# Routed attention computed for the 128 chosen queries of a router instead of for all 256 tokens

### What does this kernel compute?

```python
NQ, NK, H, DH = (128, 64, 8, 64)
q_logits = jnp.einsum('bnd,gd->bgn', x, w_qr)
q_top, q_idx = jax.lax.top_k(q_logits, NQ)
q_scores = jax.nn.sigmoid(q_top)[..., None]
queries = x[bidx, q_idx]
kv_logits = jnp.einsum('bnd,gd->bgn', x, w_kvr)
kv_top, kv_idx = jax.lax.top_k(kv_logits, NK)
kv_scores = jax.nn.sigmoid(kv_top)[:, :, None, :, None]
key_values = x[bidx, kv_idx]
q = jnp.einsum('bgnd,ged->bgne', queries, w_q)
kv = jnp.einsum('bgnd,ged->bgne', key_values, w_kv)
k, v = jnp.split(kv, 2, axis=-1)      # then split into 8 heads of 64
v = v * kv_scores
k = jnp.concatenate([nk, k], axis=-2) # one null key and value per head
v = jnp.concatenate([nv, v], axis=-2)
attn = jax.nn.softmax(jnp.einsum('bghid,bghjd->bghij', q, k) * DH ** (-0.5), axis=-1)
o = jnp.einsum('bghij,bghjd->bghid', attn, v)
o = o.transpose(0, 1, 3, 2, 4).reshape(b, g, NQ, H * DH)
o = jnp.einsum('bgne,gde->bgnd', o, w_out) * q_scores
summed = jnp.zeros_like(x).at[b2, flat_idx].add(flat_o)
counts = jnp.zeros((b, n), x.dtype).at[b2, flat_idx].add(1.0)[..., None]
return jnp.where(counts > 0, summed / jnp.clip(counts, 1e-05), null_token)
```

### Which lines change?

Only the 128 chosen queries of a router are carried through the stage. One-hot columns for the 128 queries, the 64 keys and the 64 keys times their score are multiplied with the tokens in one gather, 256 columns wide. Queries, scores, softmax, turned probabilities, heads and output then exist once a step, for 128 rows. The query columns, times their score, are turned by TensorE and kept; once a batch a product of them with the outputs of the four routers puts the rows back to their tokens (`scatter`), where a sum by VectorE stood. The own logit of a token comes from four small transposes, not from a diagonal product on GpSimd and a reduction on VectorE. Values and keys have a buffer for each router, and the null rows are written once, ahead of the steps. The steps are unrolled for all batches, and logits are made four steps ahead.

```diff
+        ranks = m.sb("ranks", [P, NQ])
+        Ls = m.sb("logits", [P, 2, 2, S])
+        rank = m.sb("rank", [P, G, TB, 2])
+        sg = m.sb("sigmoid", [P, 2, TB, 2])
+        sel = m.sb("sel", [P, 2, TB, COLS])
+        selq = m.sb("sel_scored", [P, G, TB, NQ])
+        selT = m.sb("sel_turned", [NQ, G, TB, P])
+        xs = m.sb("chosen", [D, 2, COLS])
...
+        def steps(step):
+            for b in range(-1, NB):
                 for g in range(G):
+                    step(b, g, STEPS - 1 - (b * G + g))
+        def has(b, g, k, more):
+            return k <= more and b * G + g + k >= 0
...
+                def scale(b, g):
+                    s, par = b * G + g, g % 2
+                    pool.wait_ge(routed, s + 1)
+                    pool.wait_ge(sg_ready, s + 1)
+                    pool.tensor_tensor(sel[:, par, :, S0:S0 + NK], sel[:, par, :, K0:K0 + NK],
+                                       sg[:, par, :, 1:2].to_broadcast([P, TB, NK]), ALU.mult)
+                    need(pool, selT_full, s - 3)
+                    pool.tensor_tensor(selq[:, g, :, :], sel[:, par, :, Q0:Q0 + NQ],
+                                       sg[:, par, :, 0:1].to_broadcast([P, TB, NQ]), ALU.mult).then_inc(scaled, 1)
                 def step(b, g, more):
+                    if has(b, g, 1, more):
+                        normalise(*following(b, g, 1))
+                    if has(b, g, 3, more):
+                        scale(*following(b, g, 3))
...
+                def own_logits(b, g):
+                    s = b * G + g
+                    pe.wait_ge(L_kept, s + 1)
+                    need(pe, xs_kept, s - 1)
+                    need(pe, k_kept, s - 1)
+                    need(pe, own_li, s)
+                    for i in range(TB):
+                        for r in range(2):
+                            c = 2 * i + r
+                            ins = pe.transpose(pM[:, c:c + 1], Ls[0:1, g % 2, r, i * P:(i + 1) * P],
+                                               ident[0:1, 0:1])
+                    ins.then_inc(own_full, 1)
+                def gather(b, g):
+                    s = b * G + g
+                    pe.wait_ge(scaled, s + 1)
+                    need(pe, k_kept, s)
+                    pe.wait_ge(own_li, min(s + 2, STEPS))
+                    for i in range(TB):
+                        ins = pe.matmul(pM[:, 0:COLS], xn[:, b * TB + i, :], sel[:, g % 2, i, :],
+                                        start=(i == 0), stop=(i == TB - 1))
+                    ins.then_inc(sel_full, 1)
...
                 def queries(b, g):
                     s = b * G + g
+                    need(pe, q_kept, s)
+                    need(pe, o_kept, s - 2)
                     for c in range(CH):
+                        ins = pe.matmul(pQ[:, c, :], wq[:, g, c * P:(c + 1) * P], xs[:, g % 2, Q0:Q0 + NQ],
                                         start=True, stop=True)
                     ins.then_inc(q_full, 1)
...
+                def turn_columns(b, g):
...
+                        ins = pe.transpose(pX[:, TURN0 + i * P:TURN0 + (i + 1) * P], selq[:, g, i, :], ident[:, :])
+                    ins.then_inc(selT_full, 1)
...
+                        ins = pe.matmul(pV[:, 0:D], oT[:, c, :], wo[:, g, c, :], start=(c == 0), stop=(c == CH - 1))
...
+                def scatter(b):
+                    pe.wait_ge(y_kept, G * (b + 1))
+                    pe.wait_ge(selT_kept, G * (b + 1))
+                    need(pe, meaned, b)
                     for i in range(TB):
+                        for g in range(G):
+                            ins = pe.matmul(pX[:, i * D:(i + 1) * D], selT[:, g, i, :], ysb[:, g, :],
+                                            start=(g == 0), stop=(g == G - 1))
+                    ins.then_inc(scattered, 1)
...
+                    if has(b, g, 2, more):
+                        gather(*following(b, g, 2))
+                    if has(b, g, 1, more):
+                        scores(*following(b, g, 1))
+                    if g == 0 and b >= 1:
+                        scatter(b - 1)
+                    if has(b, g, 0, more):
+                        turn(b, g, more)
+                    if has(b, g, 2, more):
+                        keys(*following(b, g, 2))
+                        queries(*following(b, g, 2))
+                        values(*following(b, g, 2))
+                    if has(b, g, 0, more):
+                        turn_columns(b, g)
+                    if has(b, g, 4, more):
+                        logits(*following(b, g, 4))
+                    if has(b, g, 0, more):
+                        values_product(b, g, more)
+                    if has(b, g, 4, more):
+                        own_logits(*following(b, g, 4))
+                    if has(b, g, 0, more):
+                        output(b, g, more)
+
+                pe.wait_ge(weights.arrived, weights.all)
+                pe.wait_ge(null_in, 2)
+                steps(step)
+                scatter(NB - 1)
...
+                def sigmoid(b, g):
                     s = b * G + g
+                    dve.wait_ge(exq_done, s + 1)
+                    c.step(dve.tensor_scalar(sg[:, g % 2], sg[:, g % 2], 1.0, None, ALU.add))
+                    dve.reciprocal(sg[:, g % 2], sg[:, g % 2]).then_inc(sg_ready, 1)
+                def rank_tile(g, i):
                     for r in range(2):
+                        c.step(dve.scalar_tensor_tensor(junk[:, :], Ls[:, g % 2, r, :], li[:, g % 2, i, r:r + 1],
+                                                        before[:, i, :], ALU.subtract, ALU.is_gt,
+                                                        accum_out=rank[:, g, i, r:r + 1]))
...
+                    c.step(dve.tensor_tensor(sel[:, g % 2, :, K0:K0 + NK],
+                                             ranks[:, None, 0:NK].to_broadcast([P, TB, NK]),
+                                             rank[:, g, :, 1:2].to_broadcast([P, TB, NK]), ALU.is_equal))
+                    dve.tensor_tensor(sel[:, g % 2, :, Q0:Q0 + NQ], ranks[:, None, :].to_broadcast([P, TB, NQ]),
+                                      rank[:, g, :, 0:1].to_broadcast([P, TB, NQ]), ALU.is_equal).then_inc(routed, 1)
...
+                        c.step(dve.scalar_tensor_tensor(xt, pX[:, i * D:(i + 1) * D], inv[:, i:i + 1], xt, ALU.mult, ALU.add))
...
+                    if has(b, g, 1, more):
+                        keep_scores(*following(b, g, 1))
+                    if has(b, g, 0, more):
+                        keep_odd(b, g)
+                    if has(b, g, 3, more):
+                        sigmoid(*following(b, g, 3))
+                        rank_tile((g + 3) % G, 0)
+                    if has(b, g, 1, more):
+                        denominators(*following(b, g, 1))
+                    if has(b, g, 3, more):
+                        rank_tile((g + 3) % G, 1)
+                        choose(*following(b, g, 3))
+                    if g == 0 and b >= 1:
+                        add_mean(b - 1)
+                    if has(b, g, 0, more):
+                        count(g)
+                    if has(b, g, 4, more):
+                        own_logits(*following(b, g, 4))
+                dve.wait_ge(const, 3)
+                dve.wait_ge(weights.arrived, weights.all)
+                dve.tensor_copy(V[NK:KK, :, :], nv[NK:KK, :, :]).then_inc(null_in, 1)
+                dve.tensor_copy(kT[:, :, :, NK:KK], nk[:, :, :, None]).then_inc(null_in, 1)
+                steps(step)
+                add_mean(NB - 1)
```

More of the change, by code:

```diff
@@ L718, in routed_attention @@
 def routed_attention(nc, A, x, xn, xnT, null, gate, ident, weights):
+    STEPS = NB * G
+    Q0, K0, S0 = 0, NQ, NQ + NK
+    COLS = NQ + 2 * NK
+    KEYS0 = COLS
+    TURN0 = TB * D
     with ExitStack() as ctx:
@@ L795, in routed_attention, with need, following, made_by @@
         y_kept = m.sem("y_kept")
-        def steps(eng, step, first):
-            first()
-            with eng.Fori(0, NB - 1) as b:
-                for g in range(G):
[L802 to L808, removed]
+        scattered = m.sem("scattered")
+        meaned = m.sem("meaned")
+        def need(eng, sem, n):
+            if n > 0:
+                eng.wait_ge(sem, n)
+        def following(b, g, k):
+            return (b, g + k) if 0 <= g + k < G else (b + 1, g + k - G)
+        def made_by(s, k, more):
+            return s + k + 1 if more >= k else STEPS
+        def steps(step):
+            for b in range(-1, NB):
+                for g in range(G):
+                    step(b, g, STEPS - 1 - (b * G + g))
+        def has(b, g, k, more):
+            return k <= more and b * G + g + k >= 0
         with nc.Block() as block:
@@ L812, in _ @@
             def _(pool):
-                pool.iota(ranks[:, :], pattern=[[1, NK]], base=0, channel_multiplier=0,
+                pool.iota(ranks[:, :], pattern=[[1, NQ]], base=0, channel_multiplier=0,
```

(194 more changed lines are left out.)

306 lines of the change are left out of this document (62 added, 244 removed).

### What does the profiler show before the change?

The page is one execution under the profiler, slowest core; times in us unless marked ns, Lnnn a source line. Parts: engine busy times, 40 slices in busy tenths (PEclk is TensorE's granted clock), DMA queues, the critical chain, the costliest instruction groups (busy, mean ns, idle before and its releaser), DMA issues. The chain is left out here.

```text
span 3494.9 us, 63114 instructions
## 1 busy us (share of the span) xinstructions
PE 3208.5 (92%) x18792; PEld 1757.8 (50%) x18792; DVE 2629.1 (75%) x5494; ACT 1959.2 (56%) x3435; POOL 383.6 (11%) x418
## 2 busy tenths in 40 slices
PE   3899999999999999997899985999999999969998
PEld 2255555555454555555666664344334343436666
DVE  3788888888888888657867774788878788854444
ACT  1277777767676767883333331456656566643222
POOL 1101010010101010002222221000000001031000
PEclk9699999999999999998989996899999999979999
DMA  3100000000000000000000000200000000000000
GB/s 97 36 1 12 4 10 6 8 8 0 16 0 16 0 8 0 1 0 1 0 0 0 0 0 15 96 6 9 9 9 3 8 9 1 1 1 1 1 0 12
DMA packets 7256, 35.48 MB, mean 10 GB/s; under 512 B 2139, under 2 KB 2504, under 8 KB 5817
## 3 DMA queue, kind: packets, MB, share of 16 engines
q1 hardware_dynamic: 7034, 32.75, 2.7%
HBM read 31.63 MB, written 1.05 MB: 9 GB/s over the span
## 5 line engine op out<-in xcount | busy, mean ns | idle before, releaser
L586 ACT ACTIVATE wa_prob<-wa_banks,wa_lift 128x512 f32<-128x512 f32 (+1 forms) x832 | 577.1, 694 | 290.9 <-DVE wa_prob_lo L660 190.7
L660 DVE TENSOR_TENSOR wa_prob_lo<-wa_prob,wa_prob_hi 128x512 f16<-128x512 f32 (+1 forms) x832 | 627.3, 756 | 100.5 <-ACT wa_prob_hi L586 99.9
L586 ACT ACTIVATE wa_prob_hi<-wa_banks,wa_lift 128x512 f16<-128x512 f32 (+1 forms) x832 | 577.9, 695 | 0.0
L1744 DVE TENSOR_REDUCE na_mx<-na_helper 128x1 f32<-128x401 f32 x1024 | 533.4, 568 | 52.5 <-PE na_helper L1530 39.2
L621 DVE TENSOR_REDUCE wa_mx<-wa_banks 128x401 f32 (+1 forms) x896 | 489.8, 570 | 73.7 <-PE wa_banks L439 67.0
L1680 ACT ACTIVATE na_prob<-na_scores 128x512 f32<-128x512 f32 (+1 forms) x832 | 443.4, 601 | 81.9 <-PE na_scores L1590 78.0
L1530 PE MATMUL na_helper<-na_k,na_q 128*128 128x401 f16 x1024 | 332.3, 342 | 7.2 <-DVE na_qc L1718 1.6
L457 PE MATMUL wa_banks<-wa_q_hi,wa_ctx_hi 97*128 (+3 forms) x832 | 320.0, 385 | 12.6 <-DMA wa_q_hi<-wa_shift 8.6
L467 PE MATMUL wa_pacc<-wa_prob_lo,wa_rows_hi 128*97 128x512 f16 (+1 forms) x832 | 317.2, 381 | 9.0 <-DVE wa_prob_lo L660 9.0
L520 PE MATMUL wa_pacc<-wa_prob_hi,wa_rows_hi 128*97 128x512 f16 (+1 forms) x832 | 320.4, 385 | 0.2
L458 PE MATMUL wa_banks<-wa_q_lo,wa_ctx_hi 96*128 (+3 forms) x832 | 318.8, 383 | 0.0
(11 more groups left out here) (242 smaller groups left out, 4898.4 us busy)
## 6 DMA issues: line engine op xcount, KB each, us to landing
wa_ctx_rows<-ctx_rows SPq DMA_DIRECT2D x8, 630.5 KB, 4.7
wa_ctxT<-ctxT SPq DMA_DIRECT2D x8, 606.6 KB
na_ctxT<-ctxT SPq DMA_DIRECT2D x8, 606.6 KB
ew_e_w<-e_w SPq DMA_DIRECT2D x1, 4608.0 KB
ew_e_w<-e_w SPq DMA_DIRECT2D x1, 2304.0 KB
all_x<-x SPq DMA_DIRECT2D x1, 1024.0 KB, 5.9
rw_r_wq<-r_wq SPq DMA_DIRECT2D x1, 1024.0 KB
rw_r_wk<-r_wk SPq DMA_DIRECT2D x1, 1024.0 KB
```

What stands on the lines that cost most here:

```text
L586: ins = act.activation(out, scores[0:keys(t), score_slot(t, par), :], ACT.Exp, scale=UNSPLIT, bias=lift[0:keys(t), :])
L660: dve.tensor_tensor(prob_lo[ks, prob_slot(t), :], prob[ks, prob_slot(t, WRING), :], prob_hi[ks, prob_slot(t), :], ALU.subtract).then_inc(l ...
L1744: dve.tensor_reduce(mx[:, p % 2, k:k + 1], helper[:, bank, 0:w], AX_X, ALU.max).then_inc(freed, 1)
```

### How fast was the old version?

| | value |
|---|---|
| median of 3 runs | 3499.7 us |
| the profiled execution | 3496.74 us, span of its core 3494.9 us |
| PE (TensorE matmul) | 3208.5 us busy, 92%, 18792 instructions |
| PEld (weight load) | 1757.8 us busy, 50% |
| DVE (VectorE) | 2629.1 us busy, 75% |
| ACT (ScalarE) | 1959.2 us busy, 56% |
| POOL (GpSimd) | 383.6 us busy, 11% |
| from 1590 to 2140 us, the routed stage | 550 us, PE 489.19, DVE 398.34, ACT 198.41, POOL 115.84 busy, mean granted clock 0.89 |

### What did the forecast say?

TensorE was taken to set the routed stage: a batch of 3 x 11.5 + 14 = 48.5 us against 66 saves 140 us over eight batches, less 20 for slow clock. Forecast 3380 us, between 3335 and 3445.

### Did it help?

The kernel takes 3351.8 us after the change (median of 4 runs, 3347.2 to 3355.17) against 3499.54 us (median of 4).

What follows compares the result with a forecast made beforehand.

Steps and rivals of the forecast that it cites:

- The ordinary step: Routed stage, any step but a batch's first: 11.2 us of TensorE work, 11.5 with waits.
- 15 - 5.5 + 1.7: Routed stage: full-clock step of about 15 us, less 5.5 of TensorE work removed, plus 1.7 added.
- what goes: TensorE per step: half of queries, heads' product and output, one score group, one turning, key scores' product; 5.5 us.
- what comes: TensorE per step: wider gather 0.4 us, turned columns and own logits 0.8, product back to tokens 0.5.
- batch's first step: Routed stage: mean and scatter lengthen the loop from scores through ranks, GpSimd's scaling and gather; 14 us.
- 140 before anything was taken back: Routed stage, eight batches: 48.5 us a batch against 66 saves 140 us.
- 20 us taken back for slow clock: Routed stage: 20 us off the forecast saving, because slow clock was still expected in some batches.
- VectorE follows: Routed stage: VectorE falls from 11.9 us a step to about 7.5, so it follows, except in a batch's first step.
- Unrolling adds little: Routed stage: unrolling and the single null write add little, null copies being mostly off TensorE's queue; no size given.
- slow stretch in each batch: Kernel before, batch's end: after 1.55 us of waiting for VectorE, 1.2 GHz; that step takes about 21 us.
- The way to a slower kernel: Routed stage: idling TensorE stays at 1.2 GHz, step about 21 us, kernel about 3640 us; chance of slower 0.07.

### Why was the prediction right in its time, and where its steps missed?

**The main cause: half the work on TensorE.** The prediction said that TensorE sets the routed stage and that carrying 128 query rows for 256 shortens its queue. It did. TensorE's busy time in the stage fell from 497.75 to 360.61 us, and the stage from 569.46 to 432.13 us. With the five halved products made twice again in the changed kernel, and nothing else undone, the time was 3493.6 us, 142 us more than the changed kernel's 3351.8 and the time of the kernel before. These products cost 4.4 us of an ordinary step; the prediction had 5.15.

**The ordinary step was mis-sized.** Forecast: 11.2 us of TensorE work and 11.5 us with waits, from 15 - 5.5 + 1.7. Measured: 9.85 us for 14.95. From start to start in the two timelines, the halved products give 4.57 us (scores 1.04, output 0.96, turning 0.93, heads 0.86, queries 0.78), the key scores' product 0.40, and shorter waits 0.98; the keys, values and logits, which were forecast as unchanged, are 0.33 us shorter. The wider gather costs 0.50 us more, the own logits 0.41, the turned columns 0.27. That is 14.95 - 6.28 + 1.18 = 9.85. The term that failed most is the waits: the prediction kept the old ones in its base of 15 us and added 0.3. Before, the output waited 0.86 us for the values and the logits 0.48 us for the copy of the odd half; after, one wait of 0.36 us is left. Two more terms were off and cancel: what goes was 0.5 us too high, and so was what comes, with 0.5 us in it for the product back to the tokens, which in truth stands in the batch's first step alone. Over 24 ordinary steps the forecast is 1.65 x 24 = 40 us too slow.

**The batch's first step was missed the other way.** Forecast: 14 us. Measured: 18.6 to 21.3 us. The step that failed is the place of the mean: the prediction put it into the loop from scores to gather, and did not see that TensorE's turning of the query columns waits for it in the middle of the queue, because both use one PSUM bank. An ordinary step of 9.85 us, 1.9 for the product back and this wait of 5.27 make 17.0; the other 1.5 to 4.2 us are the clock, which fell at each of these waits (0.78 and 0.65 in two 3 us stretches of one batch). With the turning moved behind the output, in this step alone, the wait was 1.5 us on average (10.5 us over 7) and the kernel took 3328.0 us, 24 us less. In the changed kernel the first step took 20.1 us on average (49.7 - 3 x 9.85), so over 8 batches the forecast is 6.1 x 8 = 49 us too fast. It cancels the first miss: 48.5 us were forecast for a batch, 49.7 measured (five batches between 1688.47 and 1937.07 us). That the total came so close is luck in part: two errors of 40 and 49 us had opposite signs.

**The 28 us between forecast and time.** The prediction took 66 us for a batch before, from a stretch of that length; from 1642.14 to 2046.60 us six batches take 67.4 us each. Its 48.5 us after were 1.2 us a batch too few. So 8 x (67.4 - 49.7) = 142 us were saved by this count, close to its 140 before anything was taken back, and to the 137.3 us by which the stage is shorter. The 20 us taken back for slow clock were not needed: the slow clock came, but the 67.4 and the 49.7 us hold it already. So of the 28 us, 17 lie in the stage (137.3 us saved for 120 forecast) and 10 outside it, where nothing was changed.

**"VectorE follows" was right, and tighter than it sounded.** With VectorE's maximum, subtraction, denominator sum and copy of the odd half made twice again, as for two tiles, the kernel took 3480.8 us, 129 us more, though VectorE seemed to idle 3.05 us a step. In the changed kernel the scaled columns were ready 0.13 us before the gather. In that run the gather waited for them, up to 2.2 us, and of the 122 us that the routed stage grew, 42 were waiting of TensorE and 80 were the same products at a lower granted clock (0.74 on average for 0.88). TensorE and the loop through VectorE and GpSimd both had to shrink: with the products halved and these four VectorE instructions made twice, only 16 us were left of the gain on the kernel before (ratio 0.9954). Doubling either one brings back nearly all of the time, so the two costs are not to be added.

**"Unrolling adds little" was wrong for the kernel before.** Writing out its loop and nothing else took it to 3455.3 us, 43 us less (ratio 0.9887, 0.9847 to 0.9927); the null rows alone gave 12 us, and both together 3445.9 us, 51 us less. Measured against that kernel, halving the products and the rest of the change bring 94 us and not 148. The jump cost VectorE 0.56 us between a batch's mean and the next scores, and two gaps of 0.26 and 0.16 us within the mean went with the loop too. TensorE then waited 1.55 us in place of 0.68, and in five of seven batches the granted clock fell to 0.50 for some 18 us, where with the loop written out it stayed at 1.00. (The prediction had this slow stretch in each batch.) In the changed kernel this gain is not seen as such, since its batches end with the longer wait for the mean: with the products doubled it is unrolled as well and still takes the time of the kernel before. That the wait for the mean and the extra products eat what the unrolling gives there is worked out from these runs; no run of the changed kernel with its loop kept was made.

**The way to a slower kernel did not come about.** TensorE's clock was feared at 1.2 GHz through the stage. The mean granted clock in the stage is 0.88, as before. By the Trainium skill, page "TensorE: Matmul & The Clock Gate", Part 1, the clock follows how busy TensorE has lately been; the trace agrees, as ordinary steps with one wait of 0.36 us run at 1.00 and the fall comes at the 5.27 us wait.

### What carries over to other kernels?

- Halve the work of the engine that sets a step, and look at once at the loop through the others: an engine's idle time inside a loop is no room, and doubling its work shows that in one run.
- When a step is built anew, look for each wait that crosses it in the middle of the critical engine's queue, above all one on a bank that two uses share, and put the instruction that waits at the end of the step: 24 us here.
- A wait below 2 us at the edge of a batch can cost several times its length when the clock of TensorE falls behind it: 0.87 us more of waiting went with about 38.7 us for the two steps at the edge, in place of 31.4. A hardware loop's jump in the chain that feeds the scores was enough to tip it.

### What was not expected of the hardware?

- The clock's fall hangs on small differences, and the length of the wait alone does not decide it. In the kernel before it fell at five waits of 1.55 us and held at one of 1.59 and one of 1.19. With the null rows written once it held at three waits of 1.61 or 1.62 us and fell at two of 1.61, and at one of 1.26. With the turning moved behind the output it held at three waits of 1.32 us and fell at three. With the loop written out the waits were 0.68 us, and it fell at no batch's end. One fall costs about 6 us (38.7 us for two steps in place of 32.3 in the kernel before). Which batches are hit differs, and this may be why single runs of these kernels differ by 10 to 20 us; that was not tested.
- The code ahead of the routed stage is the same in all kernels, yet the layernorm's turning before it begins at 1580.87 to 1582.10 us in four of the eight profiled executions and at 1575.28 to 1576.12 us in the other four. Some 6 us of the difference between the profiled executions before and after are of that kind, and what decides it stays open.
